# Interleaving w2 and w1 halves in a mixture-of-experts layer, with activations summed per half and a block list made by ranks

### Which function is being tuned?

```python
h = gelu(jnp.einsum('ecd,edf->ecf', buf, w1) + b1[:, None, :])
y = jnp.einsum('ecf,efd->ecd', h, w2) + b2[:, None, :]
a = jnp.einsum('ecr,erd->ecd', gelu(jnp.einsum('ecd,edr->ecr', buf, wd)), wu)
y = y + a
tok = y[e, jnp.minimum(pos_c, cap - 1)]
out = out + tok * keep[:, None].astype(x.dtype) * w[:, None]
...
sh = gelu(xt @ sw1 + sb1) @ sw2 + sb2
sh = sh + gelu(xt @ swd) @ swu
out = out + 0.2 * sh
```

### Which lines change?

The order of the halves is made anew: from the third step on, each w2 half is paired with a w1 half two steps further, and TensorE interleaves their matmuls; the s2 halves stand among the pairs, one after four pairs and one after eight, and they are cut by columns instead of rows. The low part of a w1 half is copied by itself, and multiplied with an identity matrix it is added in PSUM to the high part. The copy, the addition and the GELU work on one half at a time, with two buffers for the activations. High split buffers are released apart from low ones. At the start, the list of open blocks is made by counting ranks with matmuls instead of a search for maxima, and 72 matmuls without use are put before the first turns.

```diff
-ROUND = [("s1", 0), ("w1", 0)] + [x for k in range(1, STEPS) for x in (("w1", k), ("w2", k - 1))]\
-    + [("s2", 0), ("w2", STEPS - 1)]
-HALVES = [(kind, k, x) for kind, k in ROUND for x in range(2)]
-HALVES = [HALVES[0]] + HALVES[2:4] + [HALVES[1]] + HALVES[4:]
+HALVES = [("s1", 0, 0), ("w1", 0, 0), ("w1", 0, 1), ("s1", 0, 1), ("w1", 1, 0), ("w1", 1, 1)]
+for p in range(2 * STEPS - 4):
+    if p in (4, 8):
+        HALVES.append(("s2", 0, p // 4 - 1))
+    HALVES += [("w2", p // 2, p % 2), ("w1", p // 2 + 2, p % 2)]
+HALVES += [("w2", k, x) for k in (STEPS - 2, STEPS - 1) for x in range(2)]
...
+COPY_AT = {(k, x): n + 2 for k, x, n in W1_AT}
+SUM_AT = {(k, x): 4 if k == 0 else n + 2 for k, x, n in W1_AT}
+GELU_AT = {(k, x): 5 if k == 0 else n + (4 - x if k == STEPS - 1 else 5) for k, x, n in W1_AT}
+COMBINE = 7
...
+FILL_FIRST = 72
...
                 act.wait_ge(raw_in[n % RAW], 16 * (NHALF // RAW * e + n // RAW + 1))
-                act.wait_ge(w_used, at + 1)
+                act.wait_ge(w_hi_used, at + 1)
+                if not isinstance(e, int) or at >= SPLIT:
+                    act.wait_ge(w_lo_done, at + 1 - SPLIT)
                 nc.scalar.activation(w_s[0][:, n % SPLIT, :], raw[:, n % RAW, :], ACT.Copy).then_inc(w_hi_done, 1)
...
+                for k, x, w1_at in W1_AT:
+                    if n == COPY_AT[k, x]:
+                        act.wait_ge(w_used, NHALF * e + w1_at + 1 + SPLIT)
+                        act.wait_ge(a_turned, 2 * (STEPS * e + k) + x + 1)
+                        nc.scalar.activation(a_r[:, :], ps[0:SLOTS, 2 + x, 0:TOK], ACT.Copy).then_inc(a_copied, 1)
+                for k, x, w1_at in W1_AT:
+                    if n == SUM_AT[k, x] + 1:
+                        act.wait_ge(hid_ready, STEPS * e + max(k, 1))
+                        act.wait_ge(a_turned, 2 * (STEPS * e + k) + x + 2)
+                        nc.scalar.activation(hid_q[k % 2][:, x], two_parts[:, x, :, 0, :], ACT.Copy).then_inc(part_copied, 1)
...
+                for k, x, w1_at in W1_AT:
+                    if n == SUM_AT[k, x]:
+                        dve.wait_ge(part_copied, 2 * (STEPS * e + k) + x + 1)
+                        nc.vector.tensor_tensor(hid_q[k % 2][:, x], hid_q[k % 2][:, x], two_parts[:, x, :, 1, :], ALU.add)\
+                            .then_inc(parts_added, 1)
...
-            for r in range(NLIST // 8):
-                src, dst = (work, work2) if r % 2 == 0 else (work2, work)
-                link(nc.vector.max(order[:, 8 * r:8 * r + 8], src[:, :]))
-                link(nc.vector.match_replace(dst[:, :], order[:, 8 * r:8 * r + 8], src[:, :], -1.0))
+            link(nc.vector.tensor_copy(ranked[:, :], ps[0:NBLK, 6, 0:2]))
+            nc.vector.tensor_scalar(place[:, :], iota[:, :], ranked[:, 0:1], ranked[:, 1:2], ALU.is_equal, ALU.mult)\
+                .then_inc(place_ready, 1)
+            dve.wait_ge(list_ps, 1)
...
+            for _ in range(FILL_FIRST):
+                mm(ps[:, 7, 0:P], onesb[:, :], onesb[:, :], start=True, stop=True)
             layernorm_turn(0)
...
-            def turn_lows(e, q):
-
-                pe.wait_ge(a_copied, STEPS * e + q + 1)
-                pe.wait_ge(turned_added, STEPS * e + q + 1)
-                for j in range(4):
-                    last = turn(turned[:, j, :], a_sb[:, j * P:(j + 1) * P], ident[0:SLOTS, 0:SLOTS])
-                last.then_inc(a_turned, 1)
+            def add_low(e, q, x, j):
+
+                if j == 0:
+                    pe.wait_ge(a_copied, 2 * (STEPS * e + q) + x + 1)
+                last = mm(two_parts[:, x, j, 0, :], a_r[:, j * P:(j + 1) * P], ident_r[:, :], start=False, stop=True,
+                          skip_group_check=True)
+                if j == 1:
+                    last.then_inc(a_turned, 1)
...
+            def pair(e, n):
...
+                pe.wait_ge(w_hi_done, NHALF * e + n)
+                for j in range(2):
+                    output(e, n - 1, j, 0, 0)
+                pe.wait_ge(w_hi_done, NHALF * e + n + 1)
+                pe.wait_ge(parts_added, 2 * (STEPS * e + k) + x + 1)
+                for j in range(2):
+                    high(e, n, j)
+                    output(e, n - 1, 2 + j, 0, 0)
+                if x == 0:
+                    pe.wait_ge(hid_ready, STEPS * e + k2 + 2)
+                after_w1 = HALVES[n - 2][0] == "w1"
+                for j in range(3):
+                    high(e, n, 2 + j)
+                    output(e, n - 1, j, 1, 0)
+                if after_w1:
+                    add_low(e, k - 1 + x, 1 - x, 0)
+                output(e, n - 1, 3, 1, 0).then_inc(w_hi_used, 1)
+                if after_w1:
+                    add_low(e, k - 1 + x, 1 - x, 1)
+                pe.wait_ge(w_lo_done, NHALF * e + n)
+                output(e, n - 1, 0, 0, 1)
+                for j in range(3):
+                    high(e, n, 5 + j)
+                    last = output(e, n - 1, 1 + j, 0, 1)
+                last.then_inc(w_used, 1)
+                pe.wait_ge(w_lo_done, NHALF * e + n + 1)
+                for c in range(NC):
+                    last_high = high(e, n, NC + c)
+                    last = low(e, n, c)
+                last_high.then_inc(w_hi_used, 1)
+                last.then_inc(w_used, 1)
```

More of the change, by code:

```diff
@@ L62 @@
 AHEAD = 3
-ROUND = [("s1", 0), ("w1", 0)] + [x for k in range(1, STEPS) for x in (("w1", k), ("w2", k - 1))]\
-    + [("s2", 0), ("w2", STEPS - 1)]
-HALVES = [(kind, k, x) for kind, k in ROUND for x in range(2)]
-HALVES = [HALVES[0]] + HALVES[2:4] + [HALVES[1]] + HALVES[4:]
+HALVES = [("s1", 0, 0), ("w1", 0, 0), ("w1", 0, 1), ("s1", 0, 1), ("w1", 1, 0), ("w1", 1, 1)]
[4 more added lines that the diff above has]
+HALVES += [("w2", k, x) for k in (STEPS - 2, STEPS - 1) for x in range(2)]
 NHALF = len(HALVES)
 assert NHALF % RAW == 0 and NHALF % SPLIT == 0
-FIRST_HALF = {(kind, k): n for n, (kind, k, x) in enumerate(HALVES) if x == 0}
-COMBINE = 9
+AT = {half: n for n, half in enumerate(HALVES)}
+PAIRED = [n for n in range(1, NHALF) if HALVES[n][0] == "w1" and HALVES[n - 1][0] == "w2"]
+W1_AT = [(k, x, AT["w1", k, x]) for k in range(STEPS) for x in range(2)]
+COPY_AT = {(k, x): n + 2 for k, x, n in W1_AT}
+SUM_AT = {(k, x): 4 if k == 0 else n + 2 for k, x, n in W1_AT}
+GELU_AT = {(k, x): 5 if k == 0 else n + (4 - x if k == STEPS - 1 else 5) for k, x, n in W1_AT}
+COMBINE = 7
 COMB_BANKS = (2, 3, 4, 5)
 GROUP = E // 2 * SLOTS
-XS_AT = 32
+XS_AT = 34
 TURN = 3
@@ L117, in build @@
         any_blk = sb("any_blk", [NBLK, 1])
-        work = sb("work", [1, NLIST])
-        work2 = sb("work2", [1, NLIST])
-        order = sb("order", [1, NLIST])
+        ranked = sb("ranked", [NBLK, 2])
+        place = sb("place", [NBLK, NLIST])
+        iota = sb("iota", [NBLK, NLIST])
         pair_on = sb("pair_on", [1, NLIST // 2])
@@ L240, in build @@
         shid = late_part(0, [4, TOK])
-        hid = late_part(1024, [4, SLOTS])
-        hid_q = hid.rearrange("p (b j) s -> p b j s", b=2)
-        a_sb = late_part(1344, [HALF], rows=SLOTS)
+        hid = [late_part(1024 + 4 * SLOTS * b, [4, SLOTS]) for b in range(2)]
+        hid_q = [h_.rearrange("p (b j) s -> p b j s", b=2) for h_ in hid]
         fT = late_part(2048, [NC, TOK])
@@ L263, in build @@
         any_ready, any_ps, list_ready = sem("any_ready"), sem("any_ps"), sem("list_ready")
+        place_ready, list_ps = sem("place_ready"), sem("list_ps")
         b1_ps, b1T_ready = sem("b1_ps"), sem("b1T_ready")
-        ln_var_ready = [sem(f"ln_var_ready{n}") for n in range(3)]
-        ln_sd_ready = [sem(f"ln_sd_ready{n}") for n in range(3)]
+        ln_var_ready, ln2_var_ready = sem("ln_var_ready"), sem("ln2_var_ready")
+        ln_sd_ready, ln2_sd_ready = sem("ln_sd_ready"), sem("ln2_sd_ready")
         ln_h_ready = [sem(f"ln_h_ready{n}") for n in range(3)]
@@ L534, in half @@
                 if n == XS_AT and not (isinstance(e, int) and e == E - 1):
+                    act.wait_ge(w_used, NHALF * e + AT["w1", STEPS - 1, 1] + 1 + SPLIT)
                     expert_rows_hi(e + 1)
-                if n == 20 and isinstance(e, int) and e == E - 1:
+                if n == 10 and isinstance(e, int) and e == E - 1:
                     act.wait_ge(swub_in, 80)
@@ L565, in half @@
-                        for j in range(4):
-                            last = nc.scalar.activation(hid[:, j, :], hid[:, j, :], ACT.Gelu,
+                        act.wait_ge(parts_added, 2 * (STEPS * e + k) + x + 3)
+                        for j in range(2 * x, 2 * x + 2):
+                            last = nc.scalar.activation(hid[k % 2][:, j, :], hid[k % 2][:, j, :], ACT.Gelu,
                                                         bias=b1_e[:, 4 * k + j:4 * k + j + 1])
-                        last.then_inc(gelu_done, 1)
+                        if x == 1:
+                            last.then_inc(gelu_done, 1)
@@ L569, in half @@
+                    if n == GELU_AT[k, x] and x == 1:
```

(140 more changed lines are left out.)

133 lines of the change are left out of this document (46 added, 87 removed).

### Where does the old version spend its time?

The page is one execution under the profiler, slowest core; times in us unless marked ns, Lnnn a source line. Parts: engine busy times, 40 slices in busy tenths (PEclk is TensorE's granted clock), DMA queues, the critical chain, the costliest instruction groups (busy, mean ns, idle before and its releaser), DMA issues.

```text
span 1202.9 us, 19781 instructions
## 1 busy us (share of the span) xinstructions
PE 1167.9 (97%) x7418; PEld 933.7 (78%) x7418; DVE 930.7 (77%) x955; ACT 815.6 (68%) x1009; POOL 2.2 (0%) x8
## 2 busy tenths in 40 slices
PE   4999999998999999999999999999999999999998
PEld 3447577777878888888879888978887897879876
DVE  5113344457799889978997999799889979997997
ACT  1110243335988688959877886889688868977894
POOL 0000000000000000000000000000000000000000
PEclk9999999999999999999999999999999999999999
DMA  7605100063699999999999999899999999999991
GB/s 256 258 1 209 71 1 1 1 210 94 232 359 377 332 306 365 374 311 325 362 371 285 354 372 346 303 355 378 324 310 366 373 300 332 371 361 303 358 369 72
DMA packets 239857, 332.15 MB, mean 276 GB/s; under 512 B 15755, under 2 KB 165598, under 8 KB 239056
## 3 DMA queue, kind: packets, MB, share of 16 engines
q1 hardware_dynamic: 239824, 331.70, 81.4%
HBM read 330.63 MB, written 1.05 MB: 276 GB/s over the span
## 4 chain that ended last, share of the span: by engine, by line
PE 79%; DVE 11%; issue 4%; ACT 4%; DMA 1%; DVEq 0%; SPq 0%; ACTq 0%
PE ps L1332 15%; PE ps L1320 12%; PE ps L1325 8%; PE ps L1336 8%; PE ps L1366 7%; PE ps L1347 7%; DVE w_lo L867 6%; PE ps L1232 4%; PE ps L1123 2%; PE ps L1094 2%; ACT w_hi L524 2%; PE ps L1202 1%; DVE x_sb L860 1%; PE ps L1170 1%; PE ps L1294 1%
## 5 line engine op out<-in xcount | busy, mean ns | idle before, releaser
L867 DVE TENSOR_TENSOR w_lo<-raw,w_hi 128x2048 fp32r<-128x2048 f32 x288 | 655.3, 2287 | 73.3 <-ACT w_hi L524 71.6
L524 ACT ACTIVATE w_hi<-raw 128x2048 fp32r<-128x2048 f32 x288 | 549.5, 1914 | 139.8 <-PE ps L1336 63.9
L1320 PE MATMUL ps<-xs_hl,w_hi 128*128 128x160 f32 x2048 | 322.0, 255 | 0.0
L1320 PEld LDWEIGHTS ps<-xs_hl,w_hi 128*128 128x128 f32 x2048 | 315.9, 188 | 5.2
L1325 PE MATMUL ps<-w_lo,xs_hl 128*80 128x256 f32 x1024 | 289.8, 283 | 2.5 <-DVE w_lo L867 2.5
L1325 PEld LDWEIGHTS ps<-w_lo,xs_hl 128*80 128x80 f32 x1024 | 154.7, 151 | 8.5 <-DVE w_lo L867 5.3
L1332 PE MATMUL ps<-w_hi,hid_hi 128*80 128x512 f32 x512 | 141.0, 397 | 0.0
L1336 PE MATMUL ps<-w_lo,hid_hi 128*80 128x512 f32 x512 | 138.5, 391 | 0.0
L1332 PE MATMUL ps<-w_hi,hid_lo 128*80 128x512 f32 x512 | 138.2, 391 | 0.0
L1336 PEld LDWEIGHTS ps<-w_lo,hid_hi 128*80 128x80 f32 x512 | 75.6, 148 | 41.9
L1332 PEld LDWEIGHTS ps<-w_hi,hid_lo 128*80 128x80 f32 x512 | 75.4, 148 | 42.1 <-DVE hid_lo L883 1.6
(11 more groups left out here) (250 smaller groups left out, 1296.9 us busy)
## 6 DMA issues: line engine op xcount, KB each, us to landing
raw<-in_L_ffn_w_dram SPq DMA_DIRECT2D x256, 1024.0 KB, 6.8
raw<-in_L_ffn_sw_dram SPq DMA_DIRECT2D x32, 1024.0 KB, 7.8
ring<-in_L_attn_Wout_dram SPq DMA_DIRECT2D x4, 2048.0 KB, 15.7
ring<-in_ctx_dram SPq DMA_DIRECT2D x2, 2048.0 KB, 9.3
ring<-in_L_attn_Wkvb_dram SPq DMA_DIRECT2D x1, 4096.0 KB, 24.2
ring<-in_L_attn_Wqb_dram SPq DMA_DIRECT2D x1, 3072.0 KB, 17.4
late<-in_L_ffn_wu_dram SPq DMA_DIRECT2D x24, 128.0 KB
arena<-in_L_attn_Wkva_dram SPq DMA_DIRECT2D x1, 1280.0 KB, 16.3
```

What stands on the lines that cost most here:

```text
L524: nc.scalar.activation(w_s[0][:, n % SPLIT, :], raw[:, n % RAW, :], ACT.Copy).then_inc(w_hi_done, 1)
L867: nc.vector.tensor_tensor(w_s[1][:, n % SPLIT, :], raw[:, n % RAW, :], w_s[0][:, n % SPLIT, :].bitcast(F32), ALU.subtract).then_inc(w_lo_d ...
L1320: last = mm(two_parts[:, x, j].rearrange("p h s -> p (h s)"), hi[:, c, j * P:(j + 1) * P], xs_hl[:, c].rearrange("p h s -> p (h s)"), star ...
```

### How fast was the old version?

| what | value |
|---|---|
| time, median of 3 runs (lowest to highest) | 1203.71 us (1203.57 to 1204.66) |
| the profiled execution: its time, its span | 1204.73 us, 1202.9 us |
| busy: TensorE, VectorE, ScalarE | 1167.9, 930.7, 815.6 us |
| share of TensorE in the chain that ended last | 79% |
| one round, from its s2 matmuls to those of the next (617.61 to 729.48 us) | 111.87 us |
| subtraction for a low part (VectorE), mean | 2287 ns |
| copy to a high part (ScalarE), mean | 1914 ns |

### Did it help?

Run time went up by 1.3%.

The changed kernel takes 1219.39 us (median; 1218.88 to 1221.11), the kernel before, run beside it, 1203.78 us. The ratio is 1.0128, with a 95% interval of 1.0116 to 1.0140: slower by 15.6 us. The profiled execution after has a time of 1221.11 us and a span of 1219.3 us.

A forecast was written before the change was run, and what follows sets the result against it. TensorE was taken to bound the kernel where most of the change acts. From 1203.7 us, 19 for the rounds and 4 for the start came off and 4 for feeding costs was added: about 1185 us, range 1170 to 1201.

The forecast's parts named there:

- TensorE sets the pace: From 560 to 665 us TensorE is busy 104.83 of 105.00 us, so only shortening its own sequence pays.
- the pairs shorten its sequence by about 2.4 us a round: Expert rounds: narrow matmuls placed among wide ones and single-pass low-part additions save about 19 us over eight rounds.
- The two terms of the sum: Per expert round: about 1.9 us from separated narrow matmuls, perhaps 0.5 us from single-pass additions of the low part.
- The first term: Paired w1 halves: about 0.02 us lost per triple, 8 triples in each of 12 halves, about 1.9 us a round.
- the smaller operations of the other engines eat only 4 us of it: Copies, additions and split buffers feeding the pairs: waits in this chain become TensorE waits, 4 us taken off the gain.
- more but smaller operations: Each half gets its own two ScalarE copies and one VectorE addition; part of the 4 us taken off.
- The way to the slower side: ScalarE's copies late for all 96 pairs, 0.35 us each, 34 us in all, ending near 1218 us; slower 0.17.
- The start, 3 to 5 us earlier: Kernel start: list search replaced, about 3 us less before the first context load; fill matmuls about 1 us.
- the step that fill matmuls would bring those turns nearer 0.15 us: Kernel start: fill matmuls may bring first key turns from 0.245 us each nearer 0.15, about 1 us.

### Why was the prediction wrong?

The prediction said 1185 us, faster; it became 1219.39 us, slower by 1.28% than before. The main cause: VectorE and ScalarE deliver their parts late in three of the twelve pairs of each round, and TensorE loses 5.25 us of a round waiting, against 0.45 us before. With three loads of those engines taken off or moved (the sum of the two parts in one reduction, the splitting of the adapter weights in another place, the expert additions cut to 8 of 512 columns) the loss is 0.88 us a round and the kernel takes 1181.38 us.

- **That TensorE sets the pace, and that the pairs shorten its sequence by about 2.4 us a round**: right in the sum. Without its waits a round takes 108.8 us instead of 111.4, 2.6 us less, and 108.4 to 108.8 in all seven kernels with pairs. A narrow matmul between wide ones costs 0.07 to 0.08 us, where two in a row cost 0.18. In eight rounds that is some 21 us; 19 were foreseen. The two terms of the sum, 1.9 us for narrow matmuls that no longer follow each other and 0.5 for adding the low parts in one pass, did not come out one by one. Counted matmul by matmul, from start to start and without the losses, the 160- and 256-column ones save 3.0 us a round and those that turn or add low parts 0.3, but the 512-column ones take 1.0 us more, which was not foreseen. The first term was also worked out too small: at the rate of the 256-column matmul (0.12 us) two narrow ones need 0.15 us and not 0.16, which gives 2.9 us. So that the sum fits is in part luck.
- **That the smaller operations of the other engines eat only 4 us of it**: this step failed. The waits grew by 4.8 us a round, some 38 us in eight rounds. The 4 us came from no row: the step named VectorE's share (89%) and the chain of waits, but worked nothing out from them. Nor is the rest of the share a margin: with the three loads lightened VectorE is at the same share (93.98 of 105 us, 93.83 before) and TensorE waits hardly at all, while in the changed kernel VectorE is less busy (90.07 of 105) and TensorE waits 3.6. What counted was where the jobs stand. The forecast took one sum off for the pairs and didn't lay the other jobs of the two engines, whose places the diff moves (the expert additions, the shared expert's split, the splitting of the adapter weights from half 34 to half 30), along the pairs. Laid out, the fourth pair shows it: from 662.45 to 684.67 us VectorE was busy for 20.45 of 22.22 us, and the low part was still 1.6 us late.
- **The sum of the two parts, by half, as "more but smaller operations"**: the price was looked for in the number of operations; it lay in a wait. VectorE makes no more additions than before: two of 320 columns a step (480 ns each) became two of 160 (320 ns each), and over the whole kernel it is busy 908.1 us instead of 930.7. But VectorE, which never stood for ScalarE's copy of the one part before, stands 68.7 us for it in the stretch from 350 to 1070 us; in the diff this copy stands a half later in order than VectorE's addition (whether that place alone makes the wait was not tried). With one reduction on VectorE in place of copy and addition the kernel took 1205.31 us, 14.1 us less, the largest gain of the three; VectorE then stands 31.0 us in that stretch for TensorE's addition of the low part. The Trainium skill, "TensorE: Matmul & The Clock Gate", section "Architectural detail: the array is 16× 32×32, not 1× 128×128", says that the queues of ScalarE and VectorE are strictly first in, first out. The trace agrees: at 662.21 us VectorE had been idle for 2.24 us ahead of the addition, and the next low part began only behind it, at 662.45, though the high copy that it needs had ended at 661.31. Smaller operations also cost more for the same columns: one addition of 320 columns took 480 ns, two of 160 take 640 together. The Trainium skill, "Perfetto Trace Analysis", section "Optimizing Scalar/DVE Operations", says that each operation of these engines carries a fixed overhead and that grouping into larger ones can help an engine that is full. The 640 ns for the same columns agree. This is no part of the 14.1 us, as the reductions go by half too and take 480 ns each.
- **The way to the slower side**, every pair waiting 0.35 us for ScalarE, 1218 us: the time came out, the mechanism only in part, so the fit of the time is partly luck. Three pairs of twelve bear 4.2 of the 5.25 us (0.73, 1.59, 0.96 and 0.89), and three of these four losses end with VectorE's work, one with ScalarE's (0.96).
- **The start, 3 to 5 us earlier**: right at its low end, the first key turns came 3.3 us earlier. But the step that fill matmuls would bring those turns nearer 0.15 us failed: they still take 0.246 each (1.97 us for eight).

What stays open: the three loads are shown one by one and together, but not how the rest of the fourth pair's lateness divides between the amount of VectorE's work and its order. With the reduction one half later in VectorE's order the kernel took 1208.52 us, and the wait only moved from the low part to the reduction. Two things were not tried by themselves: ScalarE's copy set back to its old place beside the addition, and more split buffers, of which a pair holds two of three. With the three loads lightened and the buffers as they are only 0.88 us of a round are lost, so the buffers alone cost no more than that there.

### What carries over to other kernels?

When TensorE's sequence gets shorter, lay the other engines' jobs along it stretch by stretch: a job of 1 to 3 us that cost nothing where it stood can become a wait in its new place, whatever the mean busy share says. A free place for such a job is where both engines wait for TensorE, as in the two long halves of the shared expert's first weights here (12.5 us less when the splitting of the adapter weights was moved there), and not merely where TensorE's next need seems far off (15.1 us more when it was moved among the last w2 halves, ahead of the last activation's chain). An operation split over two engines puts each in the other's line; one reduction over both parts was 14.1 us cheaper here, although it takes the fuller engine longer.

### What did the runs show of the hardware?

The 72 fill matmuls ran from 6.12 us to 11.99 us. Windows of the changed kernel's start (us, TensorE, weight loads, VectorE, ScalarE, GpSimd, granted clock, DMA share, GB/s):

```profile
12.00:15.20 3.20, 2.33 (x19) 1.84 (x17) 1.74 (x3) 1.20 (x3) 0.00 (x0) 1.00 1.06 445
15.20:17.90 2.70, 0.00 (x0) 0.00 (x0) 0.00 (x0) 1.69 (x2) 0.00 (x0) 0.74 0.97 407
17.90:23.40 5.50, 5.41 (x13) 3.03 (x14) 0.69 (x1) 0.60 (x1) 0.00 (x0) 0.51 0.99 380
```

Right behind the fill, the granted clock is 1.00, the level of 2.4 GHz, and the sixteen turns of the first normalization take 1.92 us, where they took 3.68 before. (The view gives 1.00 for those too, from 14.00 to 18.50 us of the kernel before, but they start every 0.21 us, as do the key turns at 0.51 here, and the turns behind the fill every 0.11; so for that stretch of the kernel before the starts count and not the clock's column.) Then TensorE has nothing to do for 2.8 us until the context lands, and the key turns that follow run at 0.51, the level of 1.2 GHz. The fill thus sped up turns that the end doesn't wait for, and was spent when the others came.

A wait in the middle of the kernel can have the same effect, and the same wait doesn't always have it. With the splitting of the adapter weights moved among the last w2 halves, TensorE stood idle for 1.88 us ahead of the last activation's low part in every round. The windows around the end of two such waits, at 636.10 and at 751.39 us (same columns):

```profile
634.00:637.70 3.70, 1.82 (x8) 1.10 (x8) 3.70 (x4) 2.90 (x3) 0.00 (x0) 1.00 0.82 237
```

```profile
751.30:755.00 3.70, 3.61 (x10) 2.21 (x11) 3.70 (x4) 2.05 (x2) 0.00 (x0) 0.56 0.79 254
```

Behind the first, matmuls of 512 columns started every 0.23 us as elsewhere, behind the second every 0.43 us. The two cases take turns from round to round; rounds with the low clock take 116.7 us, the others 115.3. In the changed kernel no wait inside the rounds did this: from 350 to 1070 us its granted clock is 1.00.
